# The first eight feed-forward tiles of a Transformer layer moved into the value-weight stage of the second sequence

**Trace summary.** One profiled execution on the slowest core, in us unless ns is written; L12 is line 12 of the kernel. 1 busy time (PEld: TensorE's weight loads), 2 busy tenths in 40 slices (PEclk: granted clock), 3 DMA queues, 4 the chain that ended last, 5 costly groups with the idle time before them and its releaser, 6 DMA issues.

```text
span 1330.1 us, 22031 instructions; the slowest of 8 cores (1324.9 to 1330.1 us)
## 1 busy us (share of the span) xinstructions
PE 1304.4 (98%) x6270; PEld 595.0 (45%) x6270; DVE 1027.8 (77%) x1685; ACT 815.1 (61%) x1303; POOL 576.5 (43%) x413
## 2 busy tenths in 40 slices
PE   6999999999999998999999999999999999999998
PEld 3444454444444443444444444444444444444443
DVE  7466755633257898988988898898898888889884
ACT  5326634615157887676666666667667676666760
POOL 5624676548057210444444443444434434443440
PEclk9999999999999999999999999999999999999999
DMA  9996589699988892200310220130031022002003
GB/s 280 172 226 168 167 217 280 227 239 235 168 225 313 162 177 67 72 24 17 89 55 17 57 72 17 37 107 17 17 91 54 17 57 72 19 30 80 16 17 111
DMA packets 85435, 149.14 MB, mean 112 GB/s; under 512 B 40724, under 2 KB 41020, under 8 KB 85316
## 3 DMA queue, kind: packets, MB, share of 16 engines
q1 hardware_dynamic: 78100, 121.51, 30.5%
q0 software_dynamic: 6912, 25.17, 11.7%
q10 hardware_dynamic: 304, 1.06, 0.5%
HBM read 122.52 MB, written 41.97 MB: 124 GB/s over the span
## 4 chain that ended last, share of the span: by engine, by line
PE 86%; DVE 5%; issue 3%; DMA 3%; ACT 1%; DVEq 0%; POOL 0%; ACTq 0%; SPq 0%; POOLq 0%
PE pf L667 30%; PE pf L697 17%; PE pf L680 15%; PE pf L556 5%; PE pf L384 4%; PE pf L420 4%; PE pf L446 3%; PE pf L498 3%; PE pf L540 2%; DVE gb L1019 1%; PE pf L519 1%; DMA z2scr<-z2b 1%; DVE rbits L1032 1%; DVE mx L839 1%; DMA rbb<-rbscr 1%
## 5 line engine op out<-in xcount | busy, mean ns | idle before, releaser
L1450 POOL TENSOR_TENSOR gb<-gb,ga 128x512 f32<-128x512 f32 x224 | 323.0, 1442 | 476.0 <-ACT gb L1222 476.0
L1032 DVE SCALAR_TENSOR_TENSOR rbits<-ga,gb 128x512 int32<-128x512 f32 x256 | 288.4, 1126 | 0.8
L1212 ACT ACTIVATE kb<-pf,b1x 128x512 int32<-128x512 f32 x256 | 174.9, 683 | 182.8 <-PE pf L667 182.0
L680 PE MATMUL pf<-w2a,yt 128*128 128x512 bf16 x1024 | 256.9, 379 | 7.3 <-ACT yt L1230 5.4
L697 PE MATMUL pf<-w2b,yt 128*128 128x512 bf16 x1024 | 252.5, 379 | 0.1
L667 PE MATMUL pf<-z2cmA,w 128*128 128x512 bf16 x1024 | 242.2, 381 | 0.0
L667 PE MATMUL pf<-z2cmB,w 128*128 128x512 bf16 x1024 | 241.9, 379 | 0.0
L1027 DVE SCALAR_TENSOR_TENSOR gb<-rbits,gb 128x512 f32<-128x512 int32 x256 | 225.1, 879 | 0.0
L1221 ACT ACTIVATE ga<-kb 128x512 f32<-128x512 int32 x256 | 159.8, 624 | 74.7 <-DVE rbits L1032 72.1
L1222 ACT ACTIVATE gb<-kb,c 128x512 f32<-128x512 int32 x256 | 181.4, 709 | 0.0
L1009 DVE TENSOR_SCALAR rbits<-kb 128x512 int32<-128x512 int32 x256 | 111.2, 434 | 82.8 <-ACT kb L1212 80.3
(11 more groups left out here) (108 smaller groups left out, 1090.9 us busy)
## 6 DMA issues: line engine op xcount, KB each, us to landing
ring<-xs SPq DMA_DIRECT2D x48, 512.0 KB, 5.9
ring<-xt_h SPq DMA_DIRECT2D x32, 512.0 KB, 12.8
x1scr<-xo SPq DMA_DIRECT2D x32, 512.0 KB, 5.0
xh<-x1scr SPq DMA_DIRECT2D x64, 256.0 KB, 2.7
ys<-xh SPq DMA_DIRECT2D x64, 256.0 KB, 2.0
z2scr<-z2b SPq DMA_DIRECT2D x32, 256.0 KB, 3.7
w<-w_h POOLq DMA_DIRECT2D x16, 512.0 KB, 12.9
xin<-xs SPq DMA_DIRECT2D x15, 512.0 KB, 13.4
```

The source lines that it names most:

```text
L680: mm = t.matmul(bank(tt), y_tile(c, ft, tt), w2[0][:, ft, :], start=(ft == 0), stop=(ft == 31))
L1032: v.scalar_tensor_tensor(out=rbits[n % 5][:], in0=ga[n % 3][:], scalar=256.0, in1=gb[n % 3][:], op0=ALU.mult, op1=ALU.add).then_inc(S["v_h ...
L1212: a.activation(out=kb[n % 3][:], in_=bank(h_bank(n)), func=AF.Identity, bias=b1x[:, n % 32:n % 32 + 1], scale=256.0).then_inc(S["a_k"], 1)
L1450: g_.tensor_tensor(out=gb[n % 3][:], in0=gb[n % 3][:], in1=ga[n % 3][:], op=ALU.subtract).then_inc(S["g_d"], 1)
```

**Starting point.**

| | us |
|---|---|
| time before, median of 3 | 1332.67 |
| time of the profiled execution | 1332.81 |
| its span on the slowest core | 1330.1 |
| busy in the span: TensorE / VectorE / ScalarE / GpSimd | 1304.4 / 1027.8 / 815.1 / 576.5 |
| idle TensorE: `first_half` waiting for `activations`, 4 times | 5.4 |
| idle TensorE: `first_half` waiting for its first load of `w2` | 1.8 |
| idle TensorE: `out_tile` waiting for an earlier tile's `x1_tile` | 2.3 |
| value-weight stage of the second sequence, TensorE | 344.4 to 373.1 |
| output tiles of the second sequence, TensorE | 373.1 to 431.2 |
| first chunk of the feed-forward part, TensorE | 431.2 to about 520 |

**Task.**

```python
def attn(x):
    h = layernorm(x) * norm_w + norm_b
    qkv = (h @ qkv_w.T + qkv_b).reshape(B, L, 3, D)
    q, k, v = qkv[..., 0, :], qkv[..., 1, :], qkv[..., 2, :]
    w = softmax(einsum('ncq,nck->nqk', q, k * L ** -0.5), axis=2)    # 1024 x 1024 per sequence
    return einsum('nqk,nck->ncq', w, v) @ proj_w.T + proj_b + x
def ffn(x):
    h = float2fix(x @ w1 + b1, 8)                    # round to multiples of 2**-8
    h = pwlin_gelu(h)                                # 33 points on [-4, 4], linear between them, rounded
    return float2fix(h @ w2 + b2, 8)                 # w1: 1024 x 4096, w2: 4096 x 1024
x = x + attn(layernorm(x))                           # 16 x 2048 x 1024
x = x + ffn(layernorm(x))
```

**Modification.** The first eight tiles of the first chunk (`NE = 8`) are computed in `n_stage_1`, one after each of eight value-weight tiles. They use two PSUM banks of their own (0 and 1), two sets of buffers each for the intermediate values, and a buffer `ye` for the results, which a transfer copies into `yt` during the output tiles. The value-weight tiles keep six banks. The transposed load of the first chunk and two loads of `w2` come earlier, and eight loads of `w1` and six of the residual come later. The first chunk then begins with its ninth tile, and `first_half` begins at once.

```diff
...
+NE = 8
...
+def n_bank(b, s):
+    return [4, 5, 6, 7, 2, 3][s % 6] if b == 1 else s % 8
+
+
+def n_slot(b, i):
+    return i if i < 8 else i + 2 - b
...
 def h_bank(n):
+    if n < NE:
+        return n % 2
     return 4 + (n % 4 if n < 32 else n % 2)
...
+        kbe = [sb(f"kbe{i}", [128, 512], I32, OFF_P + 8192 + 2048 * i) for i in range(2)]
+        gae = [sb(f"gae{i}", [128, 512], F32, OFF_P + 12288 + 2048 * i) for i in range(2)]
+        gbe = [sb(f"gbe{i}", [128, 512], F32, OFF_GW + 2048 * i) for i in range(2)]
+        rbe = [sb(f"rbe{i}", [128, 512], I32, OFF_GW + 4096 + 2048 * i) for i in range(2)]
+        ye = sb("ye", [128, NE, 512], BF16, OFF_GW + 8192)
+
+        def kb_of(n):
+            return kbe[n % 2] if n < NE else kb[(n - NE) % 3]
+
+        def ga_of(n):
+            return gae[n % 2] if n < NE else ga[(n - NE) % 3]
+
+        def gb_of(n):
+            return gbe[n % 2] if n < NE else gb[(n - NE) % 3]
+
+        def rbits_of(n):
+            return rbe[n % 2] if n < NE else rbits[(n - NE) % 5]
...
+                    if b == 1 and m == 11:
+                        s.wait_ge(S["pe_out"], 24)
+                        s.wait_ge(S["a_i"], NE)
+                        s.dma_start(out=yt[:, :, 0, :, :].rearrange("p r t k -> p r (t k)"), in_=ye[:]
+                                    ).then_inc(S["d_ye"], 16)
                     s.wait_ge(S["v_x1"], g + 1)
...
+            for u in range(UNIT["O", 1, 0], UNIT["O", 1, 6]):
+                load(u)
             out_stores(1)
...
-                    j = s if s < 8 else s - 2
+                    j = s if s < 8 else s - 2 + b
...
+            def w1_col(ft, j):
+                o = 512 * (j % 2) + 128 * (ft % 4)
+                return slice(o, o + 128)
+
+            def ffn1(c, ft):
+                n = 32 * c + ft
+                if n >= 34:
+                    t.wait_ge(S["a_k"], n - 1)
+                elif n >= NE + 4:
+                    t.wait_ge(S["a_k"], n - 3)
+                elif 2 <= n < NE:
+                    t.wait_ge(S["a_k"], n - 1)
+                if c == 0 and ft % 4 == 0:
+                    t.wait_ge(d_w1[ft // 4], 32)
+                for j in range(8):
+                    mm = t.matmul(bank(h_bank(n)), w1[:, 4 * (ft // 4) + j // 2, w1_col(ft, j)],
+                                  z2cm[c % 2][:, j, :], start=(j == 0), stop=(j == 7))
+                mm.then_inc(S["pe_h"], 1)
...
+            def n_tile(b, s):
...
+                else:
+                    i = s if s < 8 else s - 2 + b
+                    d, h = i // 2, i % 2
+                    for kt in range(8):
+                        mm = t.matmul(bank(n_bank(b, s)), wv[:, kt, 128 * d:128 * (d + 1)],
+                                      mm_[:, kt, 512 * h:512 * (h + 1)], start=(kt == 0), stop=(kt == 7))
...
+            def n_stage_1():
+                n_first(1)
+                for s in range(4, 17):
+                    if s >= 6:
+                        wait_n_slot(1, s - 6)
+                    n_tile(1, s)
+                    if s == 4:
+                        t.wait_ge(d_z2cm[0], 128)
+                    if s < 4 + NE:
+                        ffn1(0, s - 4)
...
                 for d in range(8):
+                    if b == 1 and m == 0 and d == 0:
+                        t.wait_ge(S["a_k"], NE)
                     if m == 0:
                         t.wait_ge(S["a_n"], 8 * b + max(d + 1, 6))
...
             def first_half(c, ft):
                 t.wait_ge(S["a_i"], 32 * c + ft + 1)
+                if c == 0 and ft == 0:
+                    t.wait_ge(S["d_ye"], 16)
                 if c == 0 and ft % 4 == 0:
...
+                if c >= 1:
+                    t.wait_ge(d_z2cm[c % 2], 128 * (c // 2 + 1))
+                for ft in range(NE if c == 0 else 0, 32):
                     ffn1(c, ft)
                     if c == 0:
                         if 24 <= ft < 27:
...
             def low_bits(n):
                 v.wait_ge(S["a_k"], n + 1)
-                if n >= 5:
+                if n < NE:
+                    if n >= 2:
+                        v.wait_ge(S["a_i"], n - 1)
+                elif n >= NE + 5:
                     v.wait_ge(S["a_i"], n - 4)
-                elif n == 4:
+                elif n == NE + 4:
                     v.wait_ge(S["a_tl"], 32)
-                elif n >= 2:
-                    v.wait_ge(d_z2st[n - 2], 256)
...
+            def early_bits(n):
+                low_bits(n)
+                high_bits(n)
+
+            def early_values(n):
+                difference(n)
+                weigh(n)
+                interpolate(n)
+
+            for i in range(2):
+                n_evict(1, 2 * i + 1)
+            for k in range(NE):
+                if k in (2, 4, 6):
+                    n_evict(1, {2: 5, 4: 7, 6: 9}[k])
+                if k == 5:
+                    rb_evict(1)
+                early_bits(k)
+                if k >= 1:
+                    early_values(k - 1)
+            n_evict(1, 11)
+            early_values(NE - 1)
+            n_evict(1, 13)
+            n_evict(1, 15)
+            out_stage(1)
 
...
                 a.wait_ge(S["pe_h"], n + 1)
-                if n >= 3:
-                    a.wait_ge(S["a_g"], n - 2)
-                a.activation(out=kb[n % 3][:], in_=bank(h_bank(n)), func=AF.Identity,
+                if n >= NE + 3 or 2 <= n < NE:
+                    a.wait_ge(S["a_g"], n - (2 if n >= NE else 1))
+                a.activation(out=kb_of(n)[:], in_=bank(h_bank(n)), func=AF.Identity,
                              bias=b1x[:, n % 32:n % 32 + 1], scale=256.0).then_inc(S["a_k"], 1)
 
             def gelus(n):
                 a.wait_ge(S["v_ar"], n + 1)
...
+                if n >= NE + 3 or 2 <= n < NE:
+                    a.wait_ge(S["v_h"], n - (2 if n >= NE else 1))
+                elif n == NE + 2:
                     a.wait_ge(S["a_tl"], 32)
...
             def activations(n):
...
+                if n < NE:
+                    a.activation(out=ye[:, n, :], in_=rbits_of(n)[:], func=AF.Copy, scale=1.0).then_inc(S["a_i"], 1)
+                    return
...
-            for i in range(0, 16, 2):
+            for i in range(0, 5, 2):
                 n_evict(1, i)
-                if i == 8:
+            for k in range(NE):
+                if k in (2, 5, 7):
+                    n_evict(1, {2: 6, 5: 8, 7: 10}[k])
+                if k >= 2:
+                    activations(k - 2)
+                hidden(k)
+                if k >= 1:
+                    gelus(k - 1)
+                if k == 6:
                     store_row(1)
-                elif i == 12:
-                    spread_row(1)
+            activations(NE - 2)
+            gelus(NE - 1)
+            n_evict(1, 12)
+            spread_row(1)
+            activations(NE - 1)
+            n_evict(1, 14)
             out_stage(1)
-            hidden(1)
+            hidden(NE + 1)
             normalise2(1, 31)
-            gelus(0)
-            for n in range(2, 260):
+            gelus(NE)
+            for n in range(NE + 2, 260):
                 if n < 256:
                     hidden(n)
                 if n < 257:
                     gelus(n - 1)
-                if n >= 4:
+                if n >= NE + 4:
...
+            g_.wait_ge(d_z2cm[0], 128)
             g_.wait_ge(S["pe_mv"], 2)
-            for i in range(8, 12):
+            g_.wait_ge(S["pe_s"], 16)
+            for i in range(8, 16):
                 load_w1(i)
-            g_.wait_ge(S["pe_s"], 16)
-            for i in range(12, 16):
-                load_w1(i)
+            g_.wait_ge(S["pe_m"], 32)
+            for k in range(2):
+                load_w2a(k)
             g_.wait_ge(S["d_rbb"], 32)
...
                 g_.wait_ge(d_z2st[i], 256)
             for i in range(4):
                 g_.wait_ge(d_x1st[i], 128)
-            for k in range(8):
+            g_.wait_ge(S["a_i"], NE)
+            for k in range(2, 6):
+                load_w2a(k)
+            g_.wait_ge(S["d_ye"], 16)
+            for k in range(6, 8):
                 load_w2a(k)
             for k in range(8):
                 load_w2b(k)
...
```

More of the change, by code:

```diff
@@ L337, in sync_program @@
             s.dma_start(out=rbb[:, 256:512], in_=pbg_h).then_inc(S["d_pb"], 16)
-            for u in range(UNIT["T", 1, 6], UNIT["O", 1, 6]):
+            for u in range(UNIT["T", 1, 6], UNIT["O", 1, 0]):
                 load(u)
@@ L505, in wait_n_slot, with n_first @@
                 else:
-                    j = s if s < 8 else s - 2
+                    j = s if s < 8 else s - 2 + b
                     t.wait_ge(S["v_n"] if j % 2 else S["a_n"], 8 * b + j // 2 + 1)
-            def n_stage(b):
-                ring_banks = XB[b] + YB[b]
+            def w1_col(ft, j):
[16 more added lines that the diff above has]
+            def n_tile(b, s):
+                if s == 8:
+                    t.wait_ge(S["v_bvr"], 8)
+                    for kt in range(8):
```

(77 more changed lines are left out.)

13 lines of the change are left out of this document (5 added, 8 removed).

**Effect.** The kernel now needs 0.60% more time.

The changed kernel takes 1340.45 us (median of 6 runs, from 1338.28 us) against 1331.62 us for the kernel before, run beside it. The ratio is 1.0060 with a 95% interval of 1.0048 to 1.0071: slower by 0.6%, some 8 us. The profiled execution took 1341.03 us; its slowest core, number 4, has a span of 1338.8 us.

What follows compares the result with a forecast made beforehand. TensorE was taken to bound the kernel before and after. The sum was 1332.7 - 7.5 (first chunk) + 10 (loop and last evictions) + 3 (bias row) + 1 (transfers), about 1339 us, 8 in 10 between 1330 and 1347.

Steps and rivals of the forecast that it cites:

- The closed loop: Value-weight stage: ScalarE-VectorE rounds of about 5 us against TensorE's 3.5 us; six lose about 9 us, about 10 in all.
- the last evictions: End of value-weight stage: last tile's chain delays evictions the first output tile needs; with the loop about 10 us in all.
- The output tiles: Start of the output tiles: the bias row is spread later and the first tiles wait for it, 3 us more.
- The first chunk: First chunk: of TensorE's 7.3 us idle (late activations 5.4, first load of w2 1.8), 6 to 9 us come back.
- only gaps of TensorE can be won or lost: Whole kernel: TensorE's total work stays the same; about 14 us of matmuls only move into the value-weight stage.
- The transfers: Start of second chunk: a shorter first chunk may meet its transposed tokens, whose loads compete with w2; 1 us on average.
- The way to the other side: Value-weight stage and first chunk: loop keeps TensorE's 3.5 us pace, every gap closes, about 1325 us; faster by over 0.3%: 0.17.

**Why the prediction was right.**

**The main cause.** The change lost 0.6% because the moved tiles run in a closed loop of ScalarE and VectorE that takes 4.82 us a round where TensorE has 3.46 us of work, so the value-weight stage grew by 20.7 us for 13.8 us of moved matmuls, and the output tiles behind it by 3.7 us. The first chunk gave back 6.6 us. On the core that sets the time (core 4 of the traced execution) the shorter first chunk then ran ahead of its transfers, which cost 5.4 us in the second chunk, beside a wait of 3.15 us at the end of the first that is already taken off the 6.6 us. On that core this is 6.9 + 3.7 - 6.6 + 5.4 = 9.4 us of span. Opening the loop by letting ScalarE do the activations after the Gelus, with nothing else changed, shortened the stage from 49.4 to 44.4 us; that together with leaving out 2 MB of the loads of w2 turned the loss of 0.6% into a gain of 0.33%.

**The closed loop: right, its cost put 1.6 us too high.** The prediction named the loop and put a round at about 5 us; it took 4.82. It said that six rounds lose 9 us and the last evictions 1 us more, 10 us in all. Measured: 6.9 us before the first output tile and 1.5 us in it, 8.4 us in all (cores 3, 4 and 6 of the traced execution wait those 1.5 us; on the other five most or all of that time goes on matmuls at a lower clock). TensorE runs two tiles ahead and had the five last value-weight tiles to do, 8.8 us of work, while the last rounds ran, so that it waited only 3.0 us inside the rounds and 3.3 us for the evictions at the end. ScalarE waits in program order: the conversion of a tile needs nothing of the activations in front of it, and putting those behind it brought rounds of 3.2 to 5.6 us, 4.0 us in the mean. The Trainium skill ("TensorE: Matmul & The Clock Gate", section "Architectural detail: the array is 16× 32×32, not 1× 128×128") says that ScalarE and VectorE take their instructions strictly in order; these runs agree, since the order alone was worth 5.0 us.

**The output tiles: size about right, reason wrong.** 3 us were put on a late bias row, for which GpSimd's additions and then the output tiles would wait. The output tiles took 3.7 us more on the core followed here, of which 1.5 us are the evictions above, so 2.2 us remain. They are not the bias row's: GpSimd's first addition did come later, 6.0 us after the first output tile against 1.8 us on that core before, but both times it was ScalarE's residual that it waited for last. In the changed kernel that residual stands behind the last moved tile's activations and an eviction, and it comes last on all eight cores. Most of the 2.2 us are waits of TensorE for finished output tiles, 2.1 us against 0.6 us on the same core before; that the late additions cause them was not tried alone.

**The first chunk: right in size, but not all of it was idle time.** 6 to 9 us were to come back, out of 7.3 us of gaps; it was 6.6 us on that core and 6.4 us in the mean of the eight (88.2 to 67.9 us, less the moved 13.8). The prediction said that only gaps of TensorE can be won or lost. On core 4 the gaps of the chunk fell from 7.4 to 3.9 us, the new 3.15 us for transposed tokens among these, which is 3.5 us. The other 3 us came from the clock (in the mean of the eight cores 4.4 of the 6.4 us were gaps): before, the gaps were followed by matmuls at a lower granted clock, as these stretches of core 4 show (start and end, length, busy us and count by engine, granted clock, transfer share, GB/s); in the changed kernel the granted clock was 1.00 from 453 to 520 us.

```profile
490.00:500.00 10.00, 6.13 (x27) 2.50 (x27) 9.87 (x16) 6.93 (x13) 3.33 (x2) 0.98 0.90 194
500.00:510.00 10.00, 9.45 (x30) 3.29 (x29) 7.17 (x16) 6.79 (x13) 0.00 (x0) 0.68 0.00 0
```

**The transfers: right in kind, far too small.** The prediction said that a shorter first chunk may meet the second chunk's transposed tokens, and took 1 us on average. The second chunk grew by 1.5 us in the mean of the cores, but the time is that of the slowest core, where it grew by 5.4 us: 1.57 us of waiting for the last load of w2 and 3.8 us of lower clock after the two waits. The prediction had neither that load nor the clock. Before, the eight transposed loads also took 54 us to issue on core 0; the first chunk of 88 us hid that, the one of 68 us does not. The eight of the third chunk, issued when the loads of w2 are through, take 10.3 us there. The Trainium skill ("DMA: Bandwidth & Descriptors", section "Queues, rings and completion order") says that each transfer engine takes turns between the queues that have work for it; no view here shows the turns themselves, but the times are in line with it: beside the loads of w2 the eight transposes take 51.6 to 57.9 us to issue before the change and 46.8 to 53.0 us after it, and 34.6 to 46.9 us with 2 MB of w2 left out or loaded earlier. With 2 MB of w2 left out every core's second chunk took 110.5 us, and so it did with the same 2 MB loaded during the output tiles.

**The way to the other side** did not open: it needed the loop to keep TensorE's pace of 3.5 us. The sum of 1339 us stood within 2 us of the measured 1340.5 us; as a loss it was 6.5 us against 8.8 us, since the kernel before ran at 1331.6 us beside it. That is in part luck, because errors cancelled: the loop and the output tiles were put 2.4 us too high, the transfers 4.4 us too low on the core that sets the time.

**Left open.** With the loop opened the value-weight stage is still 1.9 us longer than its matmuls (28.7 + 13.8 = 42.5 us), nearly all of it one wait of 1.7 us for the last evictions. What makes the output tiles wait for their predecessors 1.5 us longer than before was not tried alone. Nor was the eighth load of w2's second half issued earlier: it goes out 0.4 us after the seventh has landed, 22 us after the seventh was issued, and TensorE's last wait on the slowest core is for it.

**What to carry to other kernels.**

Work moved into another stage for its idle engines is priced by the longest closed loop through those engines' program orders, not by their busy time: here both engines were idle for almost half of the stage and the loop still was 1.4 times TensorE's pace. When a stage is shortened, look at what must have landed by its end, and take the slowest core, not the mean. Price a wait of TensorE with what the clock takes after it: here waits of 3.15 and 1.57 us were followed by 3.8 us of slower matmuls. Before loads are moved to an earlier stage, see whether that stage waits for its own stores: moving 2 MB of loads out of a chunk saved 5 us or more on the late cores there and cost some 14 us and more in the stage that took them.

**What the runs showed that was not expected.**

Four loads of 512 KB added to the output tiles, whose transfers were already busy (a share of 0.86 in the changed kernel), stretched two 256 KB stores to 15.75 and 12.57 us, though not their median, and the stage by some 14 to 19 us.

Equal gaps of TensorE did not have equal ends. In the traced execution of the changed kernel every core has the same 3.29 us without a matmul before the first output tile. On cores 3, 4 and 6 the granted clock stayed at 1.00 behind it; on the other five it fell to 0.50 for a while. With the same gap it fell on 23 of 24 cores in the traces of the changed kernel run again, of the one with 2 MB of w2 left out and of the one with 2 MB loaded during the output tiles. It cost nothing at this place: on the two cores shown the first two output tiles took 9.03 us either way, since the one at full clock waited for evictions in between. The first two lines are of core 1, the last of core 4 (the matmuls, then stretches over these two tiles):

```profile
394.88 9.03 PE L629 MATMUL pf<-nn,zt 128*128 128x512 bf16 x32 [3.29 <-DVE nn L933]
394.88:403.91 9.03, 8.89 (x32) 3.27 (x32) 3.94 (x6) 6.22 (x8) 3.02 (x2) 0.81 0.38 103
394.04:403.07 9.03, 7.39 (x32) 2.89 (x32) 3.95 (x6) 6.22 (x8) 3.02 (x2) 1.00 0.47 119
```

The 3.15 us at the start of the second chunk, about as long, were followed by 0.50 for 5.8 us and 0.71 in the mean of the next 6, and there it cost 3.8 us.
